# A graph layer whose edge values take another way through memory to ScalarE

## What was changed

The column tile `eT` is stored straight from its 128 partitions, each giving two pieces of five values (20 bytes); the memory tensor is laid out by half, partition and tile, so each half is read back in the order partition-major, tile-minor. ScalarE's square reads `eb` with a stride of five elements and writes `dsq` in the old order. The transposition, `erow`, its copy and the waits on them go; `list_edges` waits for the store of the batch four before it in place of the transposition. Several operations of TensorE, VectorE and ScalarE change places within their steps.

```diff
-        e_dram = nc.dram_tensor("edge_values", (NB, TILES, P), F32).ap()
+        e_dram = nc.dram_tensor("edge_values", (NB, 2, P, TILES // 2), F32).ap()
...
-        erow = [sb(f"erow{k}", [TILES, P]) for k in range(2)]
...
-        psE = psX[0:TILES, 1, 0:P]
...
 # SyncE
-                    sp.wait_ge(S["erow_d"], m.n + 1)
-                    sp.dma_start(e_dram[bass.ds(m.n, 1)].rearrange("b t p -> (b t) p"), erow[m.p2][:, :])\
-                      .then_inc(S["e_out"], 16)
+                    sp.wait_ge(S["w_d"], TILES * (m.n + 1))
+                    sp.dma_start(e_dram[bass.ds(m.n, 1)].rearrange("b s p i -> (b p) s i"),
+                                 eT[m.p4][:, :].rearrange("p (s i) -> p s i", s=2)).then_inc(S["e_out"], 16)
                     sp.wait_ge(S["e_out"], 16 * m.n + 16)
                     wait(sp, S["dsq_d"], m.n - 1)
                     for s in range(2):
-                        src = e_dram[bass.ds(m.n, 1), s * TILES // 2:(s + 1) * TILES // 2]
-                        sp.dma_start(eb[m.p2][s * NG:(s + 1) * NG, :],
-                                     src.rearrange("b t p -> b (t p)").to_broadcast((NG, HALF)))\
+                        src = e_dram[bass.ds(m.n, 1), s].rearrange("b p i -> b (p i)")
+                        sp.dma_start(eb[m.p2][s * NG:(s + 1) * NG, :], src.to_broadcast((NG, HALF)))\
                           .then_inc(S[f"eb_in{m.p2}"], 16)
 # TensorE
-                    pe.wait_ge(S["erow_d"], min(b.n, NB))          # first_product
...
-            def edge_rows(b, m):
-                pe.wait_ge(S["w_d"], TILES * m.n + TILES)
-                wait(pe, S["oo_d"], min(prep_pair(b).pair, NB // 2))
-                wait(pe, S["erow_d"], m.n)
-                psX_free(b)
-                nc.tensor.transpose(psE, eT[m.p4][:, :], ident).then_inc(S["et_d"], 1)
 # even step: layer(s_2, 2) now ahead of filter_pair 2; first_product 0 now after filter_pair 4
 #   and adjacency; ranks from after scatter_pair 4 to after scatter_pair 6
 # odd step: first_product 1 now ahead of expands 4; into_hidden ahead of filter_pair 4;
 #   first_product 2 from after expands 8 to after filter_pair 6
 # VectorE
-                    wait(dve, S["et_d"], b.n - 3)                  # list_edges
+                    wait(dve, S["e_out"], 16 * (b.n - 3))
...
-                if (b + -1).within(NB):
-                    dve.wait_ge(S["erow_d"], b.n)                  # offsets_out
 # statistics, statistics2, silu, degrees, keys and softplus change places within their steps
 # ScalarE
-            def edge_row(b, m, odd):
-                act.wait_ge(S["et_d"], m.n + 1)
-                if odd and prep_pair(b).within(NB):
-                    act.wait_ge(S["offs_d"], prep_pair(b).pair + 1)
-                wait(act, S["e_out"], 16 * (m.n - 1))
-                a(erow[m.p2][:, :], psE, ACT.Copy).then_inc(S["erow_d"], 1)
...
-                a(dsq[:, :], eb[m.p2][:, :], ACT.Square, bias=neg_off).then_inc(S["dsq_d"], 1)
+                a(dsq[:, :].rearrange("p (i q) -> p i q", q=P), eb[m.p2][:, :].rearrange("p (q i) -> p i q", q=P),
+                  ACT.Square, bias=neg_off).then_inc(S["dsq_d"], 1)
 # odd step: squares, hidden(2, 0), softplus_of_d 1 and 2 earlier, transposed_out ahead of
 #   chunk_copies 3; even step: silu(2, 1) ahead of chunk_copies 7, neighbours_out after chunk_copies 9
```

More of the change, by code:

```diff
@@ L198, in build @@
             adjTp adjT_d ahi adjS_d maskN_d rank_d rank_c deg_d offs_d oo_d key_d
-            Qm_d Q_d kx_d w_d et_d erow_d dsq_d gau_d x_d ex_d hid_d gw_d gc_d msg_d y_mm
+            Qm_d Q_d kx_d w_d dsq_d gau_d x_d ex_d hid_d gw_d gc_d msg_d y_mm
             yT_d dp ds_d abs_d dexp_d dln_d dsp_d ep xb_d x2_d bn2_d mv2_d rs2_d nm2_d h2_d
@@ L403, in offsets @@
                 pe.wait_ge(S["deg_d"], q.pair + 1)
-                if (b + -2).within(NB):
-                    pe.wait_ge(S["erow_d"], b.n - 1)
                 psX_free(b)
@@ L485, in even_step @@
                     into_features(s_e)
-                if m.within(NB):
-                    edge_rows(b, m)
                 scatter_pair(b, 0)
                 expands(b, 2)
-                filter_pair(b, 2)
                 if s_2.within(NB):
                     layer(s_2, 2)
+                filter_pair(b, 2)
                 scatter_pair(b, 2)
                 expands(b, 4)
-                if (b + -2).within(NB):
-                    first_product(b, (b + -2).pair, 0)
                 filter_pair(b, 4)
@@ L499, in even_step @@
                     adjacency(q)
+                if (b + -2).within(NB):
+                    first_product(b, (b + -2).pair, 0)
                 scatter_pair(b, 4)
-                if q.within(NB):
-                    ranks(q)
                 expands(b, 6)
@@ L505, in even_step @@
                 scatter_pair(b, 6)
+                if q.within(NB):
+                    ranks(q)
                 expands(b, 8)
@@ L528, in odd_step @@
                 scatter_pair(b, 2)
-                expands(b, 4)
                 if (b + -2).within(NB):
                     first_product(b, (b + -2).pair, 1)
-                filter_pair(b, 4)
+                expands(b, 4)
                 if s_d.within(NB):
                     into_hidden(s_d)
+                filter_pair(b, 4)
                 scatter_pair(b, 4)
@@ L537, in odd_step @@
                 filter_pair(b, 6)
+                if (b + -2).within(NB):
+                    first_product(b, (b + -2).pair, 2)
                 if f.within(NB):
@@ L541, in odd_step @@
                 expands(b, 8)
-                if (b + -2).within(NB):
-                    first_product(b, (b + -2).pair, 2)
                 filter_pair(b, 8)
@@ L752, in even_step @@
                 s_e, s_2 = b + -E_STEP, b + -Z2_STEP
+                if f.within(NB):
+                    statistics(f, 0)
                 if s_e.within(NB):
                     residual(s_e)
-                if f.within(NB):
-                    statistics(f, 0)
                 lists_and_messages(b, 0)
@@ L759, in even_step @@
                     statistics2(s_e, 0)
+                if s_e.within(NB):
+                    statistics2(s_e, 1)
                 if f.within(NB):
@@ L763, in even_step @@
                     silu(s_2.pair, 2, 0)
-                if s_e.within(NB):
-                    statistics2(s_e, 1)
                 if y.within(NB):
@@ L770, in even_step @@
                     distances(nxt)
-                if s_2.within(NB):
-                    silu(s_2.pair, 2, 1)
                 if q.within(NB):
@@ L775, in even_step @@
                 lists_and_messages(b, 4)
+                if s_2.within(NB):
+                    silu(s_2.pair, 2, 1)
                 if nxt.within(NB):
@@ L780, in even_step @@
                 lists_and_messages(b, 6)
+                lists_and_messages(b, 8)
                 if s_2.within(NB):
@@ L786, in even_step @@
                     degrees(q.pair)
-                lists_and_messages(b, 8)
             def odd_step(b):
@@ L806, in odd_step @@
                 lists_and_messages(b, 4)
+                if q.within(NB):
+                    keys(q)
                 if s_1.within(NB):
@@ L810, in odd_step @@
                     owners(nxt)
-                lists_and_messages(b, 6)
                 if s_d.within(NB):
                     softplus(s_d.pair)
-                if q.within(NB):
-                    keys(q)
+                lists_and_messages(b, 6)
                 lists_and_messages(b, 8)
@@ L948, in even_step @@
                     gaussians(f)
-                if m.within(NB):
-                    edge_row(b, m, 0)
                 chunk_copies(b, 3)
@@ L958, in even_step @@
                     hidden(f.pair, 0, 0)
-                chunk_copies(b, 7)
                 if s_2.within(NB):
                     silu(s_2.pair, 2, 1)
+                chunk_copies(b, 7)
                 if f.within(NB):
                     hidden(f.pair, 0, 1)
+                chunk_copies(b, 9)
                 if s_e.within(NB):
                     neighbours_out(s_e, 1)
-                chunk_copies(b, 9)
                 if m.within(NB):
@@ L976, in odd_step @@
                     gaussians(f)
-                if m.within(NB):
-                    edge_row(b, m, 1)
-                chunk_copies(b, 3)
                 if q.within(NB):
                     transposed_out(q.pair)
+                chunk_copies(b, 3)
                 if s_1.within(NB):
@@ L990, in odd_step @@
                     silu(s_1.pair, 1, 1)
+                if s_d.within(NB):
+                    softplus_of_d(s_d.pair, 1)
                 if f.within(NB):
                     hidden(f.pair, 1, 1)
+                if s_d.within(NB):
+                    softplus_of_d(s_d.pair, 2)
                 chunk_copies(b, 7)
-                if s_d.within(NB):
-                    softplus_of_d(s_d.pair, 1)
+                if f.within(NB):
+                    hidden(f.pair, 2, 0)
```

(4 more changed lines are left out.)

## The program it belongs to

```python
# L0: continuous filters; e = A = adj
g  = exp(coeff * (e[..., None] - offsets)**2)          # 64 offsets from 0 to 5
h  = softplus(einsum('bijg,fg->bijf', g, W1) + b1) - LN2
Wf = (einsum('bijf,gf->bijg', h, W2) + b2) * A
rf = einsum('bjd,fd->bjf', r, Wa)
y  = einsum('bjf,bijf->bif', rf, Wf * A)
y  = (softplus(y @ Wd1.T + bd1) - LN2) @ Wd2.T + bd2
# L1: two steps of  h = swish((adj @ h) @ W + b)
h = relu(layernorm(x)); x = x + L0(h, adj, adj)
h = relu(layernorm(x)); x = x + L1(h, adj)
```

## Baseline

| | before |
|---|---|
| time, median of 3 runs | 790.24 us |
| profiled execution: time / span | 792.01 / 790.2 us |
| TensorE matmul busy | 750.4 us (95%) |
| TensorE weight load busy | 656.1 us (83%) |
| VectorE / ScalarE / GpSimd busy | 646.1 / 645.5 / 351.8 us (82 / 82 / 45%) |
| chain that ended last | TensorE 89%, "issue" 5%, ScalarE 2%, VectorE 1% |
| granted TensorE clock, mean | 0.982 of full speed |
| DMA `eb` <- `edge_values` | 128 issues of 160 KB, 3.0 us to landing |
| DMA `edge_values` <- `erow` | 64 issues of 5 KB |

### Profiler output for the unedited kernel

How to read it: one execution, slowest core, us unless ns; L and a number is a source line. 1 busy time by engine, 2 the same in 40 slices (tenths; PEclk the granted TensorE clock), 3 DMA queues, 4 the chain that set the end, 5 groups by cost and what they waited for, 6 DMA issues and landing times.

```text
span 790.2 us, 20472 instructions
## 1 busy us (share of the span) xinstructions
PE 750.4 (95%) x5510; PEld 656.1 (83%) x5510; DVE 646.1 (82%) x2865; ACT 645.5 (82%) x1281; POOL 351.8 (45%) x611
## 2 busy tenths in 40 slices
PE   3789999999999999999999999999999999999972
PEld 2668898888988898888898888988898888898861
DVE  3667888888888898888988888888898888988751
ACT  1477788988988889888888988988889889888853
POOL 5434454544455544445554544455544445531111
PEclk9999999999999999999999999999999999999985
DMA  3111111211122012211211121122022211110100
GB/s 110 32 55 55 55 49 38 63 62 54 47 62 62 30 57 62 63 38 62 62 48 40 62 62 53 48 62 62 29 59 62 60 42 55 49 46 28 55 8 14
DMA packets 46880, 40.65 MB, mean 51 GB/s; under 512 B 4784, under 2 KB 38192, under 8 KB 46768
## 3 DMA queue, kind: packets, MB, share of 16 engines
q1 hardware_dynamic: 46768, 39.35, 16.4%
HBM read 34.81 MB, written 4.52 MB: 50 GB/s over the span
## 4 chain that ended last, share of the span: by engine, by line
PE 89%; issue 5%; ACT 2%; DVE 1%; POOL 1%; DMA 1%; SPq 0%; POOLq 0%; ACTq 0%; DVEq 0%
PE psT L329 43%; PE psY L329 18%; PE psM L329 13%; PE psX L329 11%; PE psM L413 1%; PE psM L423 1%; PE psX L399 1%; ACT KG L896 1%; DMA cst<-in_packed 1%; DMA eb<-edge_values 0%; POOL xb L1107 0%; DVE Wsc L596 0%; POOL rs L1039 0%; DVE msg L604 0%; ACT dsq L913 0%
## 5 line engine op out<-in xcount | busy, mean ns | idle before, releaser
L329 PE MATMUL psT<-parts,Q 128*128 128x384 f32 (+1 forms) x1280 | 269.3, 334 | 5.8 <-DVE Wsc L596 3.8
L596 DVE SCALAR_TENSOR_TENSOR Wsc<-KG,cst,psT 128x128 f32<-128x128 f32 x640 | 195.8, 343 | 43.3 <-ACT KG L896 41.7
L896 ACT ACTIVATE KG<-psT 128x512 f32<-128x512 f32 x320 | 188.8, 590 | 39.1 <-PE psT L329 39.0
L329 PEld LDWEIGHTS psT<-wT,hid 128*128 128x128 f32 x1280 | 168.8, 190 | 59.8 <-issue 59.3
L329 PE MATMUL psT<-wT,hid 128*128 128x128 f32 x1280 | 204.2, 282 | 1.1 <-ACT hid L850 0.8
L329 PEld LDWEIGHTS psT<-parts,Q 128*128 128x128 f32 x1280 | 194.1, 193 | 10.2 <-DVE Wsc L596 3.7
L329 PE MATMUL psY<-Wsc,msg 128*128 128x128 f32 x1280 | 195.0, 275 | 0.0
L604 DVE SCALAR_TENSOR_TENSOR msg<-psT,eT,KG 128x128 f32<-128x128 f32 x640 | 193.6, 343 | 0.6 <-PE psT L329 0.2
L329 PEld LDWEIGHTS psY<-Wsc,msg 128*128 128x128 f32 x1280 | 168.4, 192 | 0.7
L1035 POOL TENSOR_SCALAR tt<-mv 128x2 f32<-128x2 f32 x32 | 7.5, 234 | 289.5 <-DVE mv L586 289.5
L845 ACT ACTIVATE ex<-psX,cst 128x768 f32<-128x768 f32 (+1 forms) x96 | 92.3, 962 | 13.6 <-PE psX L329 13.6
(11 more groups left out here) (92 smaller groups left out, 1154.6 us busy)
## 6 DMA issues: line engine op xcount, KB each, us to landing
eb<-edge_values SPq DMA_DIRECT2D x128, 160.0 KB, 3.0
xin<-in_x SPq DMA_DIRECT2D x32, 128.0 KB, 3.0
adjin<-in_adj SPq DMA_DIRECT2D x32, 128.0 KB, 3.0
xpost<-in_x SPq DMA_DIRECT2D x32, 128.0 KB, 2.8
out<-res SPq DMA_DIRECT2D x32, 128.0 KB, 2.8
edge_values<-erow SPq DMA_DIRECT2D x64, 5.0 KB
cst<-in_packed SPq DMA_DIRECT2D x1, 582.5 KB, 4.1
iota<-in_slots SPq DMA_DIRECT2D x1, 320.0 KB, 5.1
```

The costliest lines, as they stand in the source:

```text
L329: return nc.tensor.matmul(o, a, b, start=start, stop=stop)
L596: v.scalar_tensor_tensor(Wsc[b.p4][:, t * P:(t + 1) * P], KG[b.p4][:, t, 0, :], tcol[:, t:t + 1], psT[:, bank(b, t), 1, :], ALU.is_equal, ...
L896: a(KG[b.p4][:, t - 1:t + 1, :, :], psT[:, k:k + 2, 0:3:2, :], ACT.Copy).then_inc(S["gc_d"], 1)
```

## Measured

The kernel now needs 0.77% more time.

The kernel after takes 795.32 us (median of 4 runs, 794.83 to 796.27) against 789.18 us for the kernel before beside it. The ratio is 1.0077, with a 95% interval of 1.0050 to 1.0103: slower by over half a per cent, where 783.3 us and faster had been forecast. The profiled execution of the kernel after took 794.83 us, with a span of 793.0 us.

The account below looks back on a forecast made before the run. The prediction took TensorE, busy for all 300.00 us of the steady part, to bound the kernel. From 790.2 us it took 6.4 us for transpositions and 0.5 us for the tail: 783.3 us, range 779.0 to 787.5 us.

Parts of the forecast that it names:

- What taking the transposition out is worth: TensorE's stream: each transposition holds it for some 0.10 us, so removing 64 of them gains 6.4 us.
- That the strided read keeps its 0.83 us: ScalarE's square: the sum left its time unchanged, listed as 0.84 us; doubling through the strided read was only a counter-case.
- the strongest way to a slower kernel: Doubled square or pieces over 3 us slower: ScalarE delays TensorE 0.25 us per batch, giving 799 us; slower has chance 0.05.
- That only time taken out of TensorE's own stream counts: Steady part, 400 to 700 us: TensorE is always busy, so idle time on VectorE and ScalarE (88% each) is worth nothing.
- That the 20-byte pieces are hidden: Store's round trip outside the tail: hidden, with over 3 us left for slower pieces before the square needs the data.
- That the new orders give nothing: Remaining matmuls on TensorE, only put in another order: counted as 0 at a full TensorE.
- That the tail gives 0.5 us: After the last batch is listed: storing straight skips over 1.3 us, 20-byte pieces give some back; 0.5 us gained.

## Review

### Why the prediction was wrong

The main cause is the access with a stride in ScalarE's square of the edge values' differences (`dsq` from `eb`). It took 1.49 us in place of 0.83 us, and that one edit alone is worth 12.0 us in the kernel after: with its orders and its way through memory, but a square that reads without a stride, the kernel took 783.31 us, against 795.32 us with the stride (the two were timed in different series, whose kernels before took 789.99 and 789.18 us). In the old orders the same edit is worth 22.3 us (783.11 against 805.37 us, timed side by side).

- **What taking the transposition out is worth: right.** The prediction gave TensorE 0.10 us back for each of 64 transpositions and counted 783.3 us with another 0.5 us from the tail, the stretch after the last batch has been listed. With the old orders, the new way through memory and a plain square the kernel took 783.11 us, 6.9 us under the kernel before beside it. A pair of steps, two batches, went from 22.80 to 22.61 us, 0.095 us per transposition.
- **That the strided read keeps its 0.83 us: wrong, and this is the step that failed.** The sum left the square as it was. The strided read was named only as the strongest way to a slower kernel, at 0.25 us per batch, and slower had a chance of 0.05. The runs show 1.49 us. All three strided forms cost the same to within 4%: a read 20 bytes apart 1.49 us, one 16 bytes apart 1.47 us, a write 512 bytes apart 1.44 us. The estimate for that case was of the right size: 16 us on 783.3 us, where 22.3 us in the old orders and 12.0 us in the new ones were measured. The trace of before had no operation of ScalarE with a distance between neighbouring values in SBUF to read a price from, and the plain price stood in for it.
- **That only time taken out of TensorE's own stream counts: wrong in this form.** At 88% in the steady part ScalarE had room for its own sum of work, and even at 90% (269.94 us of 300) it is not full. But it works in a fixed order with the other engines. A square of 1.49 us in one place delays what stands behind it: `KG`, the copy of an expansion that VectorE's next operation reads, and `hnT`, the copy that frees a PSUM area for TensorE. In the stretch looked at VectorE idled 1.64 us for `KG`, and each pair of steps on TensorE became 0.68 us longer in the old orders (22.61 to 23.29 us) and 0.34 us longer in the new ones (22.70 to 23.04 us). An engine at nine tenths has slack on average and not at the place where an operation grew.
- **That the 20-byte pieces are hidden: right.** With a plain square both kernels that store in 20-byte pieces ran at 783 us. The store takes 2.0 us to land, and SyncE waited for the 64 stores 103.4 us in all, where it had been 61.4 us with rows of 512 bytes; the square waited 0.7 us for its data, once in the run. The Trainium skill, "DMA: Bandwidth & Descriptors", Specifications, says that transfers under 512 bytes make the DMA read, modify and write; the trace shows a wait longer by 0.66 us a store (42.0 us over 64) and none of it is seen in the kernel's time; what of it is the piece size and what the number of pieces no run here shows.
- **That the new orders give nothing: right only without the stride.** With a plain square they take 783.31 us, and the old ones 783.11 us: the same within the spread of the runs, which is over 2 us. The traces show a pair of steps 0.09 us longer in the new orders (22.70 against 22.61 us). With the strided square they save 10.1 us (795.32 against 805.37 us). They do have a stall of their own, 0.26 us per pair ahead of the second adjacency product, as ScalarE's exponential of the hidden layer (`ex`) now stands ahead of the copy of the features (`rf`) that frees the PSUM area. It is there with a plain square as well. With the strided square and the `rf` copy put first again, this stall went and the next group was late instead; the kernel took 797.93 us.
- **That the tail gives 0.5 us: not shown.** After the last first-layer product of 512 columns 50.5 us remained before, 47.4 us after and 49.2 us in the old orders with a plain square, so 1.3 us less with the removal alone. But the mean granted clock of TensorE over that stretch was 0.75 of full before and 0.78 in the other two, and no run takes clock and shorter path apart.

So the account is: 6.9 us gained by the removal, 12.0 us lost to the stride in the new orders, 0.2 us for the orders by themselves; the sum is 5.3 us lost, against the 789.99 us of the kernel before in the series of these runs. The 6.1 us of the result are against its own kernel before, 789.18 us. The prediction read the engine that bounds the kernel and the price of the removed work correctly, and took the one operation that was changed in form at its old price.

### What to carry to other kernels

When a change replaces a data rearrangement by a stride, price the strided operation first. Here an elementwise operation of 640 values on ScalarE went from 0.83 us to 1.49 us with the stride on the read and to 1.44 us with it on the write. Either rise is more than the 0.26 us copy that the change made needless.

To judge what a longer operation does to another engine, follow what stands behind it in its engine's fixed order to the next semaphore that the bounding engine waits for. The share of busy time does not show it: here TensorE read 99.6% busy (298.73 of 300 us) while it started 2% fewer matmuls than with a plain square in the old orders (2214 against 2260). Compare the distance between equal points of two steady iterations instead.

### What the hardware showed that was not expected

- A square over 128x640 f32 on ScalarE takes 0.83 us read and written in one run, 1.49 us with a read 20 bytes apart, 1.47 us with 16 bytes, and 1.44 us with writes 512 bytes apart in runs of five contiguous reads. The step from plain to strided is 0.61 to 0.66 us for 640 values, about 1.0 ns a value.
- Two rows of many contiguous values cost nothing of the kind: `ex` from PSUM takes 0.90 us for two rows of 384 values, and `hid` from `ex` in SBUF 0.94 us. So in these rows a second dimension is not what costs. Whether the write's runs of only five values add to the price of its distance no run here shows.
- The Trainium skill, "Advanced Engine Details and Errata", SBUF Cachelines, says that lines are of 16 bytes and that an access to a different line each time pays. The two strided reads agree (16 and 20 bytes apart, each value in another line if the rule holds, 1.47 and 1.49 us against 0.83). The write agrees too, at 512 bytes. "SBUF — State Buffer", Door 1: The DMA port swizzle, also of the Trainium skill, puts the stride that is free at four fp32 values; the read with a stride of four took 1.47 us, so here the measurement decides against it. Whether two values apart is free no run here shows.
